# A graph layer with relations: x loaded ahead of the sources, 3000 nodes normalised in the last turn, and a fourth tile on PE in three of four turns

## Chip, core and metric

One core of a Trainium2 chip. The metric is the device time of one execution in microseconds (us); PE is the matrix engine, DVE the vector engine, ACT the scalar engine, POOL the gather engine, SP the engine that issues plain transfers.

## The reference

3125 nodes with 64 features, 103,125 edges sorted by their destination, 16 relations. Every edge takes the features of its source through the matrix of its relation; the results are summed at the destination, x is added, and each node is normalised over its features.

```python
h = x[src]
for r in range(16):
    m += (edge_type == r)[:, None] * (h @ weight[r])
out = layernorm(x + segment_sum(m, dst, 3125))   # over the 64 features, no scale
```

## The kernel before

The edges are cut into 806 tiles of 128, and 13 tiles make a group. A turn handles two groups, its first half (u = 0) and its second half (u = 1); there are 31 turns, numbered 0 to 30 (`LAST`). Turns 0, 1 and 30 are written out, turns 2 to 29 are a loop whose body is two turns, an even and an odd one.

The features of the sources come into `rows` in two ways. POOL gathers a tile with one indirect transfer (`rows<-x_parts,gidx`, L338) from `x_parts`, a copy of x in DRAM that is split into bf16 parts. PE builds the other tiles itself: DVE and ACT write a one-hot matrix `pick` over all nodes (25 columns of nodes; DVE takes 20 of them at L537, ACT five at L423 and L429), and PE multiplies it with the split x, 25 products for a tile (L766, `fetch_own`, into `own`). PE builds four of the 13 tiles of a first half. Of a second half it builds four in odd turns and three in even ones, where POOL gathers the fourth (L334). `cut_width` sets how many columns the picks have: 516 for four tiles, 384 for three.

`aggregate` (L804) then sums the tiles into `agg`, 39 products with one-hot tiles (`onehot`, DVE L604) over node and relation. ACT copies the sums out (`take_agg`, L402), PE multiplies them with the weights (`relate`, L817), ACT copies again (`take_rel`, L446), PE transposes (`turn_rel`, L824) and DVE adds four pieces to `outT` (`add_rel`, L621). PE works in this order in turn i:

```python
fetch_own(i, 1); relate(i - 1); aggregate(i, 0)
turn_rel(i - 1); fetch_own(i + 1, 0); aggregate(i, 1)
```

Since edges are sorted by destination, late turns touch late nodes. In the last turn, x is centred in place (L629, L631), transposed by PE (L842) and added to `outT` by DVE (L646); behind the last `turn_rel`, PE transposes the whole of `outT` back (L914) in four pieces (`YCUT`), and each goes through square, sum, variance, root, reciprocal and multiply (L522 to L680) and is stored by SP (L299).

At the start, ACT issues the loads of x (L361) on its queue and SP those of the sources, destinations and types. ACT and DVE split x into three bf16 parts (L366, L554, L370, L558), SP writes `x_parts` (L280), and POOL's first gather waits for that.

Of the kernel before, what the change touches and what calls it, by code (L numbers as in the profile page):

```python
# [5 lines left out]
def gnn_resnorm(nc, x, src, dst, etype, weight, out):  # L6
# [15 lines left out]
    N, D = x.shape  # L22
# [5 lines left out]
    FEWER = 3  # L28
    LATE = GT - 3
# [35 lines left out]
    YCUT = (0, 8, 16, 21, NB)  # L65
    YT = len(YCUT) - 1
    YB = 8
# [8 lines left out]
    with ctx:  # L76
# [26 lines left out]
        far = sb("far", [G, GT])  # L103
# [32 lines left out]
        y, sq = x_sb, x_rest  # L136
# [17 lines left out]
        g_ramp = sb("g_ramp", [P, NB, NP])  # L154
# [16 lines left out]
        xT_done, xT_taken = sem("xT_done"), sem("xT_taken")  # L171
# [11 lines left out]
        y_ready, out_done = sem("y_ready"), sem("out_done")  # L183

        g_prep, g_setT, g_set, g_w_in = sem("g_prep"), sem("g_setT"), sem("g_set"), sem("g_w_in")
# [10 lines left out]
        def group_loop(eng, body, first=0, last=LAST + 1):  # L196

            assert LAST % 2 == 0
# [21 lines left out]
        def cut_width(u, odd):  # L220

            return CUTW[u] if own_count(u, odd) == OWN[u] else FEWER * P // CUT
# [10 lines left out]
        def y_bank(n):  # L233

            bank = (own[0], own[1], own[2], rel)[n]
            k = YCUT[n + 1] - YCUT[n]
            return bank[0:NP, 0:k * D].rearrange("p (b d) -> p b d", d=D)
# [4 lines left out]
        def go_general(eng):  # L242
# [4 lines left out]
            return eng.If(v > 0)  # L247

        @block.sync
        def _(sp):  # L250
# [15 lines left out]

            load(src_i, src, src_in, row(src))
# [14 lines left out]
            def turn(i, odd):  # L282
                spread_sources(i, 0)
                spread_sources(i, 1)
# [7 lines left out]
            group_loop(sp, turn, first=2)  # L292
            with go_general(sp):
                sp.dma_start(g_w[:, :, :], weight.rearrange("r k d -> k r d")).then_inc(g_w_in, 16)
            for n in range(YT):
                b0, b1 = YCUT[n], YCUT[n + 1]
                sp.wait_ge(y_ready, n + 1)
                for p0, p1 in PARTS:
                    sp.dma_start(out.rearrange("(p b) d -> p b d", b=NB)[p0:p1, b0:b1, :], y[p0:p1, b0:b1, :]).then_inc(out_done, 16)  # L299
# [3 lines left out]
        def _(pool):  # L303
# [13 lines left out]
            pool.memset(outT[:, :], 0.0).then_inc(out_zeroed, 1)  # L317

# [4 lines left out]
            def fetch(i, u, odd):  # L323
# [9 lines left out]
                if own_count(u, odd) == FEWER:  # L333
# [8 lines left out]
            def turn(i, odd):  # L342
                fetch(i, 0, odd)
                fetch(i, 1, odd)
            group_loop(pool, turn)

            with go_general(pool):
                pool.iota(g_ramp[:, :, :], pattern=[[1, NB], [NB, NP]], base=0, channel_multiplier=0,
# [8 lines left out]
        def _(act):  # L357
            for n in range(2):
                b0, b1 = XHALF[n], XHALF[n + 1]
                for p0, p1 in PARTS:  # L360
                    act.dma_start(x_sb[p0:p1, b0:b1, :], x.rearrange("(p b) d -> p b d", b=NB)[p0:p1, b0:b1, :]).then_inc(x_in[n], 16)  # L361

# [9 lines left out]
            act.wait_ge(srcT_done, 1)  # L372
            iv = idx[:, :].rearrange("p (g j) -> p j g", j=GT)
            for n, (j0, j1) in enumerate(((0, 8), (8, GT))):
                act.activation(iv[:, j0:j1, :], own[n][:, 0:(j1 - j0) * G].rearrange("p (j g) -> p j g", g=G), ACT.Copy).then_inc(idx_done, 1)
            act.wait_ge(idx_done, 2)

# [6 lines left out]
            def narrow_sources(i, u, odd):  # L384
# [4 lines left out]
                w = cut_width(u, odd)  # L389
# [18 lines left out]
            def act_picks(i, u, part, odd):  # L408
# [12 lines left out]
                if part < 2:  # L421
                    for b in range(b0, b1):
                        last = act.activation(away[:, b, 0:CUT * cut_width(u, odd)].rearrange("p (c w) -> p c w", c=CUT), src_h[u][:, :, 0:cut_width(u, odd)], ACT.Abs,  # L423
                                              bias=node_neg[:, VPICK + b:VPICK + b + 1])
                    last.then_inc(away_ready, 1)
                else:
                    act.wait_ge(away_ready, part - 1 if is_first(i) else i * 4 + (2 * u + part - 3))
                    for b in range(b0, b1):
                        last = act.activation(pick[u][:, VPICK + b, 0:CUT * cut_width(u, odd)], away[:, b, 0:CUT * cut_width(u, odd)], ACT.Relu, bias=one[:, :], scale=-1.0)  # L429
# [3 lines left out]
            def take_pair(i, u, k, odd):  # L433
# [3 lines left out]
                n = min(2, own_count(u, odd) - 2 * k)  # L437
# [16 lines left out]
            act_picks(0, 0, 2, False)  # L454
            act_picks(0, 0, 3, False)
# [4 lines left out]
            narrow_sources(1, 0, True)  # L460
            act_picks(1, 0, 0, True)
            take_pair(0, 0, 0, False)
            act_picks(1, 0, 1, True)
            take_pair(0, 0, 1, False)
# [7 lines left out]
            def turn(i, odd, more=True):  # L472
                if more and not is_first(i):
                    narrow_sources(i + 1, 0, not odd)
                if not is_first(i):
                    take_agg(i - 1, 1)
                if more and not is_first(i):
                    act_picks(i + 1, 0, 0, not odd)
                if has_own(i, 1):
                    take_pair(i, 1, 0, odd)  # L480
# [450 lines left out]
```

## Time and profile before

| what | us |
|---|---|
| median of 3 runs | 767.24 (767.16 to 768.2) |
| the profiled execution's own time | 768.61 |
| its span, from the first to the last instruction | 766.8 |
[...]

In the rows below, a timeline row gives start, duration, engine, line, operation, output and input with their shapes, the number of instructions, and in brackets the idle time before the first of them and what ended it. The duration of several instructions reaches from the start of the first to the end of the last. PEld is the loading of weights, which overlaps the products.

### The profile page before, as it was taken

The numbers are of one execution on the slowest core, as the hardware profiler recorded it, in microseconds if no ns is written. First come the engines' busy times: TensorE is split into PE (matmuls) and PEld (weight loads), VectorE is DVE, ScalarE is ACT, GpSimd is POOL, SyncE is SP. The second block draws the span as 40 slices with busy tenths as digits, with TensorE's granted clock in tenths as the row PEclk, the third lists the DMA queues.
The fourth block names the chain that finished last, engine by engine and source line by source line (L and its number), as shares of the span: only waits on it lengthen the run. The fifth ranks groups of instructions, "written<-read, shape, count | busy, mean of one in ns | idle before, by whom it ended". The sixth has DMA issues, their size and how long they took to land.

```text
span 766.8 us, 25286 instructions
## 1 busy us (share of the span) xinstructions
PE 688.8 (90%) x8746; PEld 668.3 (87%) x8747; DVE 655.5 (85%) x2201; ACT 628.4 (82%) x1217; POOL 555.2 (72%) x591
## 2 busy tenths in 40 slices
PE   2779999999999999989998998999989999999955
PEld 1579999999999999989898998999989899998955
DVE  5998898989899898988989889798989989889814
ACT  5678988989898898988888897898988889897713
POOL 3777777777777777777777777777777777777760
PEclk9979999999999999999999999999999999999975
DMA  8322222222222222222222322322322222321111
GB/s 209 89 70 81 80 72 80 80 67 79 81 75 70 81 81 65 81 77 68 82 79 66 82 79 65 82 73 71 82 68 76 82 70 74 82 76 54 52 50 43
DMA packets 29901, 58.93 MB, mean 77 GB/s; under 512 B 11656, under 2 KB 11906, under 8 KB 29882
## 3 DMA queue, kind: packets, MB, share of 16 engines
q0 software_dynamic: 18464, 37.85, 17.9%
q1 hardware_dynamic: 11110, 20.02, 9.4%
q10 hardware_dynamic: 308, 0.80, 0.5%
q8 instruction: 12, 0.20, 0.1%
q14 instruction: 7, 0.06, 0.0%
HBM read 56.23 MB, written 2.40 MB: 76 GB/s over the span
## 4 chain that ended last, share of the span: by engine, by line
PE 55%; POOL 18%; issue 10%; ACT 7%; DMA 5%; DVE 4%; ACTq 1%; POOLq 0%; DVEq 0%
PE own L766 42%; POOL rows L338 17%; PE agg L804 8%; DMA rows<-x_parts,gidx 4%; PE rel L817 4%; ACT pick L429 3%; DVE pick L537 2%; ACT away L423 1%; DMA x_sb<-in_x 1%; POOL rows L334 1%; ACT rows L439 1%; PE own L914 1%; PE own L842 0%; ACT rows L438 0%; ACT gidx L382 0%
## 5 line engine op out<-in xcount | busy, mean ns | idle before, releaser
L338 POOL DMA_INDIRECT rows<-x_parts,gidx x558 | 530.9, 951 | 181.1 <-issue 163.3
L766 PE MATMUL own<-xp,pick 125*128 125x192 bf16 x5725 | 490.9, 247 | 24.1 <-ACT pick L429 11.3
L766 PEld LDWEIGHTS own<-xp,pick 125*128 125x128 bf16 x5725 | 473.3, 98 | 37.6 <-issue 31.8
L537 DVE TENSOR_SCALAR pick<-src_h,node 125x516 bf16<-125x516 f16 (+1 forms) x1220 | 459.4, 456 | 36.8 <-ACT src_h L390 36.8
L423 ACT ACTIVATE away<-src_h,node_neg 125x516 bf16<-125x516 f16 (+1 forms) x305 | 192.5, 693 | 9.0 <-PE own L766 7.4
L429 ACT ACTIVATE pick<-away,one 125x516 bf16<-125x516 bf16 (+1 forms) x305 | 192.1, 697 | 0.0
L804 PE MATMUL agg<-onehot,rows 128*128 128x112 bf16 x2418 | 136.8, 216 | 36.7 <-DMA rows<-x_parts,gidx 27.3
L804 PEld LDWEIGHTS agg<-onehot,rows 128*128 128x128 bf16 x2418 | 126.8, 100 | 42.3 <-issue 40.2
L604 DVE TENSOR_SCALAR onehot<-ramp,krel 128x112 bf16<-128x112 bf16 x806 | 148.9, 261 | 0.0
L438 ACT ACTIVATE rows<-own 128x384 bf16<-128x384 f32 x122 | 57.4, 470 | 78.2 <-PE own L766 77.8
L402 ACT ACTIVATE aggT<-agg 64x512 f32<-64x512 f32 x124 | 72.9, 588 | 20.5 <-PE agg L804 19.0
L394 ACT ACTIVATE agg<-zeros 128x1024 f32<-128x1024 bf16 x64 | 65.8, 1028 | 2.0
L621 DVE TENSOR_TENSOR outT<-outT,rel 64x32 f32 x124 | 22.3, 180 | 50.1 <-PE rel L824 37.5
L817 PE MATMUL rel<-w_pair,aggT 128*128 128x64 f32 x496 | 60.1, 275 | 0.0
L817 PEld LDWEIGHTS rel<-w_pair,aggT 128*128 128x128 f32 x496 | 58.4, 193 | 0.0
L390 ACT ACTIVATE src_h<-src_b 125x516 f16<-125x516 int32 (+1 forms) x61 | 36.7, 601 | 0.1
L439 ACT ACTIVATE rows<-own 128x128 bf16<-128x128 f32 x122 | 32.4, 266 | 0.0
L334 POOL DMA_INDIRECT rows<-x_parts,gidx x16 | 15.1, 946 | 4.9 <-issue 4.9
L382 ACT ACTIVATE gidx<-idx 128x13 int32 (+1 forms) x62 | 13.1, 211 | 6.8 <-DMA rows<-x_parts,gidx 6.7
L646 DVE TENSOR_TENSOR outT<-outT,own 64x500 f32<-64x500 f32 (+1 forms) x7 | 6.4, 971 | 8.9 <-PE own L842 8.8
L446 ACT ACTIVATE rel_rows<-rel 128x64 f32<-128x64 f32 x31 | 7.0, 226 | 3.9 <-PE rel L817 3.9
L747 PE MATMUL own<-ident,src_f 62*128 62x62 f32 x13 | 1.6, 313 | 8.7 <-DVE src_f L550 8.7
(67 smaller groups left out, 89.1 us busy)
## 6 DMA issues: line engine op xcount, KB each, us to landing
src_b<-in_src SPq DMA_DIRECT2D x61, 258.0 KB
rows<-x_parts,gidx POOLq DMA_INDIRECT x577, 2.4
x_parts<-xp SPq DMA_DIRECT2D x1, 728.0 KB
x_parts<-xp SPq DMA_DIRECT2D x1, 672.0 KB
out<-x_sb SPq DMA_DIRECT2D x2, 224.0 KB
x_sb<-in_x ACTq DMA_DIRECT2D x1, 364.0 KB
x_sb<-in_x ACTq DMA_DIRECT2D x1, 336.0 KB
src_i<-in_src SPq DMA_DIRECT2D x1, 312.0 KB
```

Of the source, the lines that this page charges most:

```text
L338: pool.indirect_dma_start(rows[:, u, j, :], None, x_parts, bass.IndirectOffsetOnAxis(ap=gidx[:, u, j:j + 1], axis=0)).then_inc(rows_in[u] ...
L394: act.activation(agg[u][:, :, :], zeros[:, :].rearrange("p (h k) -> p h k", h=2), ACT.Copy).then_inc(agg_copied[u], 1)
L402: act.activation(aggT[q * D:(q + 1) * D, :, u, :], agg[u][q * D:(q + 1) * D, :, :].rearrange("d h (n r two) -> d r (h n) two", r=RQ, two=2 ...
L423: last = act.activation(away[:, b, 0:CUT * cut_width(u, odd)].rearrange("p (c w) -> p c w", c=CUT), src_h[u][:, :, 0:cut_width(u, odd)], A ...
L429: last = act.activation(pick[u][:, VPICK + b, 0:CUT * cut_width(u, odd)], away[:, b, 0:CUT * cut_width(u, odd)], ACT.Relu, bias=one[:, :], ...
L438: act.activation(rows[:, u, 2 * k:2 * k + n, 0:SPLIT * D], pair[:, 0:n, 0:SPLIT * D], ACT.Copy).then_inc(own_rows[u], 1)
L439: act.activation(rows[:, u, 2 * k:2 * k + n, SPLIT * D:RP * D], pair[:, 0:n, 0:D], ACT.Copy).then_inc(own_rows[u], 1)
L537: v.tensor_scalar(pick[u][:, b, 0:CUT * cut_width(u, odd)], src_h[u][:, :, 0:cut_width(u, odd)], node[:, b:b + 1], None, ALU.is_equal).the ...
L604: last = v.tensor_scalar(onehot[:, u, j, :], ramp[:, :, 0:R], krel[:, bass.ds(i * (2 * GT) + (u * GT + j), 1)], None, ALU.is_equal)
L766: return nc.tensor.matmul(own_slot(u, h), pick[u][:, b, h * P:(h + 1) * P], xp[:, b, 0:SPLIT, :].rearrange("p s d -> p (s d)"), start=(b = ...
L804: last = nc.tensor.matmul(agg[u][:, int(j >= HALF[1]), bass.ds(at[j], KEYS)], rows[:, u, j, s * D:(s + 2) * D], onehot[:, u, j, :], start= ...
L817: last = nc.tensor.matmul(rel[:, 0:D], aggT[:, q, :, :].rearrange("d u n -> d (u n)"), w_pair[:, q, :], start=(q == 0), stop=(q == RQ - 1))
```

## The change

Both halves of x are loaded ahead of the sources, the first by ACT's queue and the second by SP's. ACT reads the source indices out of PE's bank after its first picks are begun, and DVE casts the sources after the split of x and the destinations after its first picks.

The loop body is four turns instead of two (`CYCLE`; `kind` is the turn's number modulo four). PE builds four tiles of the second half in all turns but those of kind 0, eight turns in all; there POOL still gathers the fourth.

Nodes 0 to 2999 are normalised in the last turn. Their x is loaded a second time in another order of nodes (125 rows of 24 columns, and the last 125 nodes as one more column). In the last turn ACT centres x with 25 activations, PE puts x into three banks with products by the identity, and adds `outT` to the same banks with 24 products as soon as turn 29 is added. ACT and DVE then normalise three pieces of eight columns, and SP stores them. The last turn's two halves go through the weights separately (`relate_first`, `relate_last`), the second one straight into the transposed form, and only the last 125 nodes are normalised behind them. A test in the prologue sends the program to its slow general path if the last turn touches a node below 3000. `y` has memory of its own.

```diff
+    CYCLE = 4
...
-    YCUT = (0, 8, 16, 21, NB)
+    YCUT = (0, 8, 16, 24, NB)
     YT = len(YCUT) - 1
+    EARLY = YT - 1
+    EB = YCUT[EARLY]
+    SETTLED = EB * NP
...
-        y, sq = x_sb, x_rest
+        y, sq = sb("y", [NP, NB, D]), x_rest
...
+            assert LAST % CYCLE == 2
             for i in range(first, 2):
-                body(i, i % 2 == 1)
-            with eng.Fori(1, LAST // 2) as k:
-                body(k * 2, False)
-                body(k * 2 + 1, True)
+                body(i, i)
+            with eng.Fori(0, LAST // CYCLE) as k:
+                for n in range(2, CYCLE + 2):
+                    body(k * CYCLE + n, n % CYCLE)
             if last > LAST:
-                body(LAST, False)
-        def own_count(u, odd):
-            return OWN[u] if u == 0 or odd else FEWER
+                body(LAST, LAST % CYCLE)
+        def own_count(u, kind):
+            return FEWER if u == 1 and kind == 0 else OWN[u]
+        def next_kind(kind):
+            return (kind + 1) % CYCLE
...
+        def load_x(eng, n):
+            b0, b1 = XHALF[n], XHALF[n + 1]
+            for p0, p1 in PARTS:
+                eng.dma_start(x_sb[p0:p1, b0:b1, :], x.rearrange("(p b) d -> p b d", b=NB)[p0:p1, b0:b1, :]).then_inc(x_in[n], 16)
...
+            load_x(sp, 1)
             load(src_i, src, src_in, row(src))
             spread_sources(0, 0)
             load(dst_i, dst, dst_in, row(dst))
...
+            group_loop(sp, turn, first=2, last=LAST)
+            sp.wait_ge(rest_done, 2)
+            for p0, p1 in PARTS:
+                sp.dma_start(x_sb[p0:p1, 0:EB, :], x[0:SETTLED, :].rearrange("(p b) d -> p b d", b=EB)[p0:p1, :, :]).then_inc(x_again, 16)
+                sp.dma_start(x_sb[p0:p1, EB, :], x[SETTLED + p0:SETTLED + p1, :]).then_inc(x_again, 16)
+            turn(LAST, LAST % CYCLE)
+            ov = out[0:SETTLED, :].rearrange("(p b) d -> p b d", b=EB)
+            def store(n, done):
+                b0, b1 = YCUT[n], YCUT[n + 1]
+                for p0, p1 in PARTS:
+                    if b1 <= EB:
+                        sp.dma_start(ov[p0:p1, b0:b1, :], y[p0:p1, b0:b1, :]).then_inc(done, 16)
+                    else:
+                        sp.dma_start(out[SETTLED + p0:SETTLED + p1, :], y[p0:p1, EB, :]).then_inc(done, 16)
+            for n in range(EARLY):
+                sp.wait_ge(y_ready, n + 1)
+                store(n, out_done)
...
+            load_x(act, 0)
...
+            narrow_sources(0, 0, 0)
+            act.wait_ge(const_set, 5)
+            act_picks(0, 0, 0, 0)
+            act.wait_ge(srcT_done, 1)
+            iv = idx[:, :].rearrange("p (g j) -> p j g", j=GT)
+            for n, (j0, j1) in enumerate(((0, 8), (8, GT))):
+                act.activation(iv[:, j0:j1, :], own[n][:, 0:(j1 - j0) * G].rearrange("p (j g) -> p j g", g=G), ACT.Copy).then_inc(idx_done, 1)
+            act.wait_ge(idx_done, 2)
             group_indices(0, 0)
-            narrow_sources(0, 0, False)
-            act.wait_ge(const_set, 5)
-            act_picks(0, 0, 0, False)
-            act_picks(0, 0, 1, False)
+            act_picks(0, 0, 1, 0)
...
+            def center_x():
+                act.wait_ge(x_mean_done, 2)
+                for b in range(NB):
+                    last = act.activation(x_sb[:, b, :], x_sb[:, b, :], ACT.Identity, bias=x_mean[:, b:b + 1])
+                last.then_inc(x_centered, 1)
...
+            for n in range(EARLY):
+                square(n, (y_done, n + 1), sq_done)
+                if n >= 1:
+                    root(n - 1, (var_done, n), std_done)
+            root(EARLY - 1, (var_done, EARLY), std_done)
+            take_rel_first()
+            take_last()
...
+            dve.wait_ge(src_in, 64)
+            v.tensor_copy(src_f[:, :], src_i[:, :]).then_inc(src_cast, 1)
+            dve.wait_ge(const_set, 5)
+            picks(0, 0, 0)
             dve.wait_ge(dst_in, 64)
             step(v.tensor_copy(dst_f[:, :], dst_i[:, :]))
...
+            def mean_x():
+                dve.wait_ge(x_again, 64)
+                v.tensor_reduce(x_mean[:, :], x_sb[:, :, :], AX.X, ALU.add).then_inc(x_mean_done, 1)
+                dve.wait_ge(x_mean_done, 1)
+                v.tensor_scalar(x_mean[:, :], x_mean[:, :], -1.0 / D, None, ALU.mult).then_inc(x_mean_done, 1)
...
+                    mean_x()
...
+                    for n in range(EARLY):
+                        variance(n, sq_done, sqsum_done, var_done)
+                        if n >= 1:
+                            finish(n - 1, std_done, rstd_done, y_ready)
+                    finish(EARLY - 1, std_done, rstd_done, y_ready)
+                    add_rel(i, more=False)
...
+                    if j == FEWER and own_count(u, kind) == FEWER:
+                        pe.wait_ge(fourth_in, (i // CYCLE + 1) * 16 if isinstance(i, int) else i * (16 // CYCLE) + 16)
...
+            def relate_first():
+                pe.wait_ge(agg_copied[0], LAST * 3 + 3)
+                pe.wait_ge(rel_added, LAST * 4)
+                for q in range(RQ):
+                    last = nc.tensor.matmul(rel[0:2 * SPAN, 0:D], aggT[:, q, 0, :], w_pair[:, q, :], start=(q == 0), stop=(q == RQ - 1))
+                last.then_inc(rel_ready, 1)
+            def turn_first():
+                pe.wait_ge(rel_taken, LAST + 1)
+                nc.tensor.transpose(rel[0:D, D:D + 2 * SPAN], rel_rows[0:2 * SPAN, :], ident[0:2 * SPAN, 0:2 * SPAN]).then_inc(relT_ready, 1)
+            def relate_last():
+                pe.wait_ge(agg_copied[0], (LAST + 1) * 3 + 1)
+                pe.wait_ge(agg_copied[1], LAST * 3 + 3)
+                for q in range(RQ):
+                    last = nc.tensor.matmul(agg[0][0:D, 0, 0:2 * SPAN], w_pair[:, q, :], aggT[:, q, 1, :], start=(q == 0), stop=(q == RQ - 1), skip_group_check=True)
+                last.then_inc(last_ready, 1)
...
+            def add_x(n):
+                b0, b1 = YCUT[n], YCUT[n + 1]
+                nc.tensor.matmul(y_bank(n), ident[0:NP, 0:NP], x_sb[:, b0:b1, :], start=True, stop=False, skip_group_check=True)
+            def add_messages(n, done):
+                b0, b1 = YCUT[n], YCUT[n + 1]
+                for b in range(b0, b1):
+                    nodes = outT[:, 0:SETTLED].rearrange("d (p b) -> d b p", b=EB)[:, b, :] if b < EB else outT[:, SETTLED:N]
+                    last = nc.tensor.matmul(y_bank(n)[:, b - b0, :], nodes, ident[0:D, 0:D],
+                                            start=False, stop=(b == b1 - 1), skip_group_check=True)
+                last.then_inc(done, 1)
...
+                if not more:
+                    pe.wait_ge(x_centered, 1)
+                    for u in range(2):
+                        pe.wait_ge(own_rows[u], (own_turns(LAST, u) + 1) * 4)
+                    for n in range(EARLY):
+                        add_x(n)
+                aggregate(i, 0, kind, window_starts(i, 0))
                 turn_rel(i - 1)
                 if more:
-                    fetch_own(i + 1, 0, not odd)
+                    fetch_own(i + 1, 0, next_kind(kind))
                 else:
-                    transpose_x(0, 3)
-                aggregate(i, 1, odd, window_starts(i, 1))
+                    pe.wait_ge(rel_added, 4 * LAST)
+                    for n in range(EARLY):
+                        add_messages(n, y_done)
+                    relate_first()
+                aggregate(i, 1, kind, window_starts(i, 1), more)
                 if not more:
-                    transpose_x(3, XT)
-                    relate(i)
-                    turn_rel(i)
+                    turn_first()
+                    relate_last()
             group_loop(pe, turn, last=LAST)
...
+            for n in range(EARLY, YT):
+                add_x(n)
+                add_messages(n, y_done)
```

## Rows read from the trace of the kernel before

**Rows 1.** POOL's gathers, by tile: duration min/median/max in ns, first and last start.

```profile
L338 POOL DMA_INDIRECT rows<-x_parts,gidx x558: 940/945/2412, 20.7 to 744.1; - x186
```

**Rows 2.** The page's transfers: count, KB each, median us from issue to landing.

```profile
rows<-x_parts,gidx POOLq DMA_INDIRECT x577, 2.4
```

**Rows 3.** PE in order of time, from 81 to 217 us.

```profile
81.94 6.36 PE L766 MATMUL own<-xp,pick 125*128 125x192 bf16 x75 [0.52 <-ACT pick L429]
...
171.77 6.36 PE L766 MATMUL own<-xp,pick 125*128 125x192 bf16 x75 [0.55 <-ACT pick L429]
...
190.62 2.10 PE L804 MATMUL agg<-onehot,rows 128*128 128x112 bf16 x39
193.40 8.41 PE L766 MATMUL own<-xp,pick 125*128 125x192 bf16 x100 [0.68 <-issue]
...
205.78 8.41 PE L766 MATMUL own<-xp,pick 125*128 125x192 bf16 x100 [0.18 <-issue]
214.03 2.09 PE L804 MATMUL agg<-onehot,rows 128*128 128x112 bf16 x39
216.68 0.50 PE L766 MATMUL own<-xp,pick 125*128 125x192 bf16 x4 [0.55 <-ACT pick L429]
```

**Rows 4.** Stretches: length, busy us (count) of PE, PEld, DVE, ACT, POOL; PEclk, DMA, GB/s.

```profile
171.77:216.68 44.91, 43.06 (x566) 42.25 (x566) 40.63 (x140) 39.83 (x79) 33.95 (x37) 1.00 0.27 76
306.64:352.89 46.25, 43.22 (x565) 42.27 (x566) 40.70 (x140) 40.04 (x79) 34.97 (x38) 1.00 0.28 75
722.54:766.80 44.26, 27.91 (x237) 26.09 (x237) 18.51 (x46) 12.26 (x26) 17.55 (x17) 0.71 0.16 46
...
60.00:120.00 60.00, 58.03 (x758) 57.07 (x756) 53.51 (x185) 52.45 (x102) 45.37 (x49) 1.00 0.30 81
...
467.80:471.30 3.50, 3.44 (x26) 3.32 (x27) 2.45 (x7) 3.15 (x6) 2.78 (x3) 0.51 0.44 104
```

**Rows 5.** PE in order of time: an aggregate that waits, and products after 467 us.

```profile
329.14 0.61 PE L804 MATMUL agg<-onehot,rows 128*128 128x112 bf16 x9 [1.88 <-DMA rows<-x_parts,gidx]
...
468.68 9.69 PE L766 MATMUL own<-xp,pick 125*128 125x192 bf16 x100
```

**Rows 6.** ACT in order of time: the last picks for four tiles and for three.

```profile
191.35 1.95 ACT L429 ACTIVATE pick<-away,one 125x516 bf16<-125x516 bf16 x3
...
214.77 1.62 ACT L429 ACTIVATE pick<-away,one 125x384 bf16<-125x384 bf16 x3
```

**Rows 7.** The first 60 us in order of time.

```profile
10.02 0.84 ACT L366 ACTIVATE xp<-x_sb 125x768 bf16<-125x768 f32 x1 [1.43 <-DMA x_sb<-in_x]
...
13.64 1.01 DVE L560 CAST dst_f<-dst_i 62x1664 f32<-62x1664 int32 x1
...
15.84 7.87 DVE L537 TENSOR_SCALAR pick<-src_h,node 125x516 bf16<-125x516 f16 x20 [1.19 <-ACT src_h L390]
...
43.40 3.82 PE L804 MATMUL agg<-onehot,rows 128*128 128x112 bf16 x39 [9.22 <-DVE onehot L604]
```

**Rows 8.** The last turn and what follows, in order of time.

```profile
722.54 6.35 PE L766 MATMUL own<-xp,pick 125*128 125x192 bf16 x75 [0.36 <-ACT pick L429]
...
728.73 1.92 PE L817 MATMUL rel<-w_pair,aggT 128*128 128x64 f32 x16
...
735.20 2.59 PE L842 MATMUL own<-ident,x_sb 125*64 125x125 f32 x12
...
747.73 1.21 ACT L402 ACTIVATE aggT<-agg 64x512 f32<-64x512 f32 x2 [10.24 <-PE agg L804]
...
753.38 1.11 DVE L621 TENSOR_TENSOR outT<-outT,rel 64x32 f32 x4 [1.48 <-PE rel L824]
...
763.63 0.42 DVE L680 TENSOR_TENSOR x_sb<-rel,rstd 125x256 f32<-125x256 f32 x1
```

**Rows 9.** Transfer queues from 60 to 120 us, then from 120 to 700: packets, MB, share.

```profile
q8 instruction: 6, 0.10, 0.6%
...
q1 hardware_dynamic: 7201, 13.21, 7.9%
```

More of the change, by code:

```diff
@@ L102, in gnn_resnorm @@
         reach = sb("reach", [G, GT])
-        far = sb("far", [G, GT])
+        far = sb("far", [G, GT + 2])
+        least = sb("least", [G, 1])
         shift = sb("shift", [G, GT])
@@ L233, in y_bank @@
         def y_bank(n):
-            bank = (own[0], own[1], own[2], rel)[n]
+            bank = own[n % 3]
             k = YCUT[n + 1] - YCUT[n]
@@ L406, in take_agg, with take_last, take_rel_first, act_picks @@
                 clear_agg(u)
-            def act_picks(i, u, part, odd):
+            def take_last():
+                for h in range(2):
+                    if h == 0:
+                        act.wait_ge(bank_done, 1)
+                        act.wait_ge(rel_ready, LAST)
+                    else:
+                        act.wait_ge(agg_ready[1], LAST + 1)
+                    for q in range(2):
+                        last = act.activation(aggT[q * D:(q + 1) * D, :, 1, h * SPAN:(h + 1) * SPAN],
+                                              agg[1][q * D:(q + 1) * D, h, :].rearrange("d (n r two) -> d r n two", r=RQ, two=2)[:, :, :, q],
+                                              ACT.Copy)
+                        if h == 1:
+                            last.then_inc(agg_copied[1], 1)
+                act.wait_ge(agg_copied[1], LAST * 3 + 3)
+                clear_agg(1)
+            def take_rel_first():
+                act.wait_ge(rel_ready, LAST + 1)
+                act.wait_ge(relT_ready, LAST)
+                act.activation(rel_rows[0:2 * SPAN, :], rel[0:2 * SPAN, 0:D], ACT.Copy).then_inc(rel_taken, 1)
+            def act_picks(i, u, part, kind):
                 if part == 0:
@@ L513, in _ @@
                     act.activation(g_rowsT[:, :], rel[0:D, 0:P], ACT.Copy).then_inc(g_T_taken, 1)
-            act.activation(std[:, 0:1], one[:, :], ACT.Sqrt).then_inc(table_loaded, 1)
-            act.wait_ge(table_loaded, 1)
-            for n in range(YT + 1):
-                if n < YT:
-                    b0, b1 = YCUT[n], YCUT[n + 1]
-                    act.wait_ge(y_done, n + 1)
-                    act.activation(sq[:, b0:b1, :], y_bank(n), ACT.Square).then_inc(sq_done, 1)
-                if n >= 1:
-                    b0, b1 = YCUT[n - 1], YCUT[n]
-                    act.wait_ge(var_done, n)
-                    act.activation(std[:, b0:b1], var[:, b0:b1], ACT.Sqrt).then_inc(std_done, 1)
+                for n in range(EARLY):
+                    square(n, (g_y_done, n + 1), g_sq_done)
+                    root(n, (g_var_done, n + 1), g_std_done)
+            for n in range(EARLY, YT):
+                square(n, (y_done, n + 1), sq_done)
+                root(n, (var_done, n + 1), std_done)
         @block.vector
@@ L530, in _, with picks @@
             v = nc.vector
-            def picks(i, u, odd):
+            def picks(i, u, kind):
                 dve.wait_ge(src_h_ready[u], own_turns(i, u) + 1)
@@ L620, in add_rel @@
                     o = outT[:, bass.ds(at[h], SPAN)]
-                    v.tensor_tensor(o, o, rel[0:D, D + h * SPAN:D + (h + 1) * SPAN], ALU.add).then_inc(rel_added, 1)
+                    r = rel[0:D, D + h * SPAN:D + (h + 1) * SPAN]
+                    if h >= 2 and not more:
+                        r = agg[0][0:D, 0, (h - 2) * SPAN:(h - 1) * SPAN]
+                        dve.wait_ge(last_ready, 1)
+                    v.tensor_tensor(o, o, r, ALU.add).then_inc(rel_added, 1)
             onehots(0, 0)
@@ L807, in aggregate @@
                             start=(j in HALF and s == 0), stop=(j + 1 in HALF and s == SPLIT - 1), skip_group_check=True)
+                    if j + 1 == HALF[1] and u == 1 and not more:
+                        last.then_inc(bank_done, 1)
                 last.then_inc(agg_ready[u], 1)
```

250 lines of the change are left out of this document (117 added, 133 removed).

## The prediction

> **What bounds the kernel now.** The windows view of a steady pair of turns comes first: PE is busy 43.2 of 46.25 us, DVE 40.7, ACT 40.0, POOL 35.0 [rows 4]. No engine stands out, so the order of the waits has to decide. The second view is POOL's gathers. There are 577 [rows 2], one for each tile that PE doesn't build itself; one takes 0.945 us, and the first and last starts are 20.7 and 744.1 us [rows 1]. That is 723.4 us over 576 steps, 1.256 us a step, and 0.945 of it is busy: a queue that never pauses, whose gaps don't count as busy. From 20.7 to 745.1 us the kernel can't be shorter than POOL's list.
>
> The third view is PE in order of time, to see when PE waits for that list. The loop body is two turns. From 171.77 to 216.68 us no product waits for a gather and the two turns take 44.91 us; from 306.64 to 352.89 they take 46.25, which is 37 gathers of 1.25 [rows 3, 4], and the aggregate at 329.14 us stands 1.88 us on a landing [rows 5]. So PE comes late out of the prologue, runs free at 44.9 us a pair, catches up with POOL between these stretches, and is then held to POOL's pace. The last view is the end: the last aggregate is done only when ACT's copy starts at 747.73, and behind it come the last product with the weights, transposes of the whole output and the normalisation, whose last multiply starts at 763.63 us [rows 8].
>
> **The change part by part.** *The loop.* Eight of the sixteen fourth gathers go: POOL's list loses 8 x 1.25 = 10.0 us. PE gets 25 products for each, seven times in the loop and once in the last turn. A turn with three tiles takes PE 21.63 us (171.77 to 193.40), one with four 23.28 (193.40 to 216.68) [rows 3]. Part of that is ACT's: before the second half's products PE waits for ACT's last picks, and from the aggregate to the products it is 2.78 us where three picks of 516 columns take 1.95, and 2.65 where three of 384 take 1.62 [rows 3, 6]. A four-tile turn followed by wide picks is thus 23.41. Four turns of the new body: 21.63 + 2 x 23.41 + 23.28 = 91.73 us. POOL needs 73 x 1.25 = 91.25 for them; before, two pairs at POOL's pace took 92.5. So the steady state gains 0.75 us a cycle, PE becomes the bound by half a microsecond, and the slack that it used for catching up is gone. Seven cycles are 642.1 us; before, it is 640.6 from 81.94 to 722.54 [rows 3, 8]. The loop alone gets 1.5 us *longer*. DVE's wider picks cost at most 7.87 x 132/516 = 2.0 us a turn [rows 7], and the products that wait for them start 2 us later for their own reasons (25 more products ahead); without that cover they would add up to 2.0 us to two or three turns of four.
>
> *The head.* Before, the second half of x arrives at 10.02 us; the split of x follows, then the cast of the destinations (1.01 us), and DVE's first picks start at 15.84 [rows 7]. With both halves of x ahead of the sources I expect the second at about 7 us, the split done some 1.4 us sooner (its first half can't move as far), the sources' cast behind it and the destinations' behind the picks. The picks start 2.5 us sooner; what follows (minimum, maximum, keys, second picks, one-hot tiles) has a cast and a small instruction more ahead of it, and starts 1.35 us sooner. PE's first aggregate at 43.40 waits for just that chain [rows 7]: 1.35 off. Bounds: nothing, if x lands no sooner; 2.5, if the cast is covered.
>
> *The tail.* Before, from the last turn's second-half products (722.54) to the end of the span it is 44.26 us [rows 4, 8]. After, from the same point: 100 products 8.25 (205.78 to 214.03 [rows 3], 0.16 less than the row's 8.41, an overlap that comes off the next ones too); product with the weights 1.92 - 0.16 = 1.76 [rows 8]; then three f32 products of 512 columns that put x into banks. No row shows these. Line 817 is two records for each f32 product, 16 in 1.76 us, so 0.22 us at least; the 12 f32 transposes of 125 columns take 0.2 us each [rows 8], so two passes scaled by columns are 1.65 at most. I take 0.87, about the middle, as that row stands in a half-clock stretch: 2.6 in all (0.7 to 5.0). First aggregate 1.92; transpose and DVE's four adds 1.6 (the adds are 1.11 [rows 8]). 24 products that add the messages, at 0.22: 5.3 (2.6 for one pass, 10.6 at half clock). First half's weights 1.76, last aggregate 1.92. That makes 25.1 us. No gather is late in it: POOL may begin its last 18 once turn 29's first aggregate is done, 10.9 us before the products (as 205.78 to 216.68), they take 22.5 and 2.4 to land, and are there at 14 us, where the last aggregate begins at 23. Behind it: two half copies on ACT 0.8 (two whole ones take 1.21), weights 1.8, two of the four adds 0.7, then one column of nodes instead of 25: bank, square, sum, root, reciprocal, multiply 2.2 (a multiply of four columns takes 0.42 [rows 8]; 1.5 to 4), and the write, 2.75 from the last multiply's end to the end of the span as before. Sum 33.4 us, 10.9 less than 44.26. ACT's 25 centring activations of 64 columns are 2.3 us by scaling the 0.54 of 384 columns, 13.5 by taking it whole [rows 6]; I take 4. They and the second load of x lie under the 100 products and the turns before; x is wanted at 10 us, so the upper price would cost 4 us. SP's two source loads queue behind the load of x and are wanted a turn later.
>
> *Sum.* +1.5 - 1.35 - 10.9 = -10.75 us. The profiled execution's own time is 768.61, span 766.8 and 1.8 around it, which gives 757.9; it ran 1.4 above the median of 767.24, and against that the sum gives 756.5. I say **757 us**.
>
> *A price that hangs on code size.* PE's code arrives in pieces: six, 0.10 MB, from 60 to 120 us, in which PE does 758 products and 756 weight loads, some 66 bytes for each; the list of queues from 120 to 700 us has no piece and ends at the data queue q1 [rows 4, 9]. So the two-turn body, 565 + 566 of them or 75 KB, stays where it is. The four-turn body has 2312, 153 KB. Rows show that 75 KB are kept; none shows whether 153 are. [...]
>
> **The rivals.** *First, PE stalls at every jump back: the other side.* PE being the bound, nothing pays for it. A piece takes 0.6% of 16 engines' 60 us over six, 0.96 us [rows 9], a gather 2.4 from issue to landing [rows 2]: 2.4 to 3.4 us a jump, of which 0.86 lies under ACT's picks (2.78 less the aggregate's 1.92). Left 1.5 to 2.5. [...] Six jumps: 9 to 23 us, 766 to 780, most likely 773. It turns the sign from 1.8 us a jump. For it: 153 KB is twice what was seen to stay. Against: no row shows PE waiting for code; the first pass through the body, from 81.94, keeps the pace of later ones.
>
> *Second, the tail at half clock.* Before, the granted clock is 0.71 from 722.54 on [rows 4]. The new work is denser, which speaks against it. Some 5 us more in the f32 products: 762.
>
> *Third, POOL stays the bound and its 10 us come whole.* It ends at 745.1 - 10 - 1.4 = 733.7, lands 2.4 later, some 9.5 us of tail: 746. Against it: PE's 91.73.
>
> *Fourth, fewer gathers shorten nothing.* That is in the forecast: in the loop PE uses the gain up.
>
> **How the numbers follow.** Forecast (753 to 760) 0.42; first rival 0.47, of which 0.10 within 0.2% of 767.2 and 0.37 above; second 0.08; third 0.03. 0.2% is about what a measurement of this kernel can tell from no change. Faster is 0.42 + 0.08 + 0.03 = 0.53, the same 0.10, slower 0.37. The first rival has nearly even odds and the opposite sign, so the range is wide: 753 to 777 leaves out the third rival, the forecast's lowest end and jumps of over 3.3 us, together 0.2. The forecast's own range is 753 to 760.
>
> **What would show it.** Right: turns 2 to 29 in cycles of 91.7 us, no aggregate waiting for a gather; pauses on POOL; the first aggregate near 42 us; some 33 us from the last turn's second-half products to the end. Wrong: PE idle for 3 us or more every fourth turn, with code pieces all through the loop and half clock behind it; or f32 products in the last turn that take far more than 8 us together.

## The result and the profile after

The changed kernel takes 790.76 us (median of 8 runs, 787.69 to 791.72) against 767.9 (8 runs) for the kernel before: a ratio of 1.0289, with an interval of 1.0272 to 1.0306. It is slower by 22.9 us, outside the range and on the other side of the forecast. The profiled spans are 788.7 and 766.8 us.

The page of the kernel after, first busy time and instructions of each engine, then the queue that brings the engines' code (pieces, MB, share of 16 engines), then the chain that ended last:

```profile
PE 712.4 (90%) x8970; PEld 694.4 (88%) x8971; DVE 658.4 (83%) x2195; ACT 645.0 (82%) x1244; POOL 545.7 (69%) x585
...
q8 instruction: 84, 1.38, 0.7%
...
PE 83%; issue 7%; ACT 5%; DVE 4%; DMA 1%; ACTq 0%; DVEq 0%
...
L381 POOL DMA_INDIRECT rows<-x_parts,gidx x558 | 529.4, 949 | 208.9 <-issue 156.3
L855 PE MATMUL own<-xp,pick 125*128 125x192 bf16 x5925 | 512.0, 249 | 44.2 <-issue 37.9
```

The same queue on the page of before:

```profile
q8 instruction: 12, 0.20, 0.1%
```

PE now waits 37.9 us for "issue" ahead of its products, which is idle time that the profile puts down to no other engine (5.6 us before), and there are 84 pieces of code against 12. No aggregate of a turn waits for a gather any longer: POOL has stopped being the bound, as forecast.

PE and one row of ACT in order of time, kernel after: the first aggregate, answering to [rows 7], the first products of turn 2, and the first jump back (the end of turn 5 and the beginning of turn 6), answering to [rows 3]:

```profile
41.62 3.73 PE L893 MATMUL agg<-onehot,rows 128*128 128x112 bf16 x39 [9.23 <-DVE onehot L687]
...
79.94 8.42 PE L855 MATMUL own<-xp,pick 125*128 125x192 bf16 x100 [0.85 <-ACT pick L486]
...
168.73 2.09 PE L893 MATMUL agg<-onehot,rows 128*128 128x112 bf16 x39
169.46 1.95 ACT L486 ACTIVATE pick<-away,one 125x516 bf16<-125x516 bf16 x3
174.09 10.08 PE L855 MATMUL own<-xp,pick 125*128 125x192 bf16 x100 [3.27 <-issue]
...
196.63 2.09 PE L893 MATMUL agg<-onehot,rows 128*128 128x112 bf16 x39
199.32 0.90 PE L855 MATMUL own<-xp,pick 125*128 125x192 bf16 x9 [0.61 <-issue]
```

From the aggregate to the products it is 5.36 us at the jump and 2.69 one turn later, with no jump between. ACT's last picks are no cause: they start at 169.46 and take 1.95, so they are done 2.7 us before the products begin. The windows behind the jump (columns as in [rows 4]):

```profile
174.09:177.50 3.41, 3.41 (x26) 3.27 (x27) 3.41 (x10) 1.44 (x3) 2.78 (x3) 0.61 0.41 109
177.50:184.00 6.50, 6.50 (x76) 6.46 (x75) 5.51 (x22) 2.50 (x5) 4.77 (x6) 0.94 0.19 54
```

After the pause the granted clock is 0.61 of full speed on the mean of 3.4 us (0.50, half clock, from 174.9 on), and the hundred products take 9.91 us to the next operation instead of 8.25.

The last turn, PE, its weight loads and ACT in order of time, kernel after, answering to [rows 8]; and its stretches, the second and third of line 954 alone (PE and PEld, PEclk, DMA, GB/s):

```profile
746.24 8.41 PE L855 MATMUL own<-xp,pick 125*128 125x192 bf16 x100 [0.67 <-issue]
748.63 6.08 ACT L538 ACTIVATE x_sb<-x_sb,x_mean 125x64 f32<-125x64 f32 x25 [0.23 <-DVE x_mean L730]
756.25 2.79 PE L947 MATMUL own<-x_sb,ident 125*125 125x512 f32 x6
762.38 12.09 PE L954 MATMUL own<-ident,outT 64*125 64x64 f32 x48 [1.32 <-DVE outT L708]
776.30 3.35 PE L893 MATMUL agg<-onehot,rows 128*128 128x112 bf16 x39
784.39 0.40 PE L947 MATMUL own<-x_sb,ident 125*125 125x64 f32 x2 [2.66 <-issue]
```

```profile
746.24:788.70 42.46, 34.14 (x286) 31.64 (x286) 11.79 (x42) 18.69 (x53) 10.39 (x11) 0.81 0.14 39
...
762.38:765.30 2.92, 2.92 (x12) 2.92 (x12) 1.00 0.00 0
765.30:774.40 9.10, 9.10 (x38) 8.98 (x37) 0.50 0.07 18
```

The span splits into three. Turn 2 starts at 79.94 instead of 81.94 us [rows 3]: -2.0. From there to the last turn's second-half products it is 666.3 us (to 746.24) instead of 640.6 [rows 3, 8]: +25.7. From them to the end it is 42.46 instead of 44.26 [rows 4]: -1.8. Together +21.9, the difference of the spans. Nearly all of the loop's excess lies at its six jumps back. There the aggregate and the products are 5.36, 5.59, 5.78, 5.48, 5.51 and 5.50 us apart, 16.5 more than six times the 2.78 of [rows 3], and the hundred products behind each pause take 9.57 to 9.91 us instead of 8.25, 8.9 more in all: 25.4 us, or 4.2 a jump. Less these excesses, each of the seven cycles takes 91.6 us.

### The profile page after: what moved, and what is told of

Read it like the earlier page. It is cut to its first block, busy times and chain, and to the rows that moved or that the text cites. A ratio compares the mean times of both kernels' runs of the same rounds, so it can differ in the third digit from the quotient of the medians.

```text
span 788.7 us, 25591 instructions
## 1 busy us (share of the span) xinstructions
PE 712.4 (90%) x8970; PEld 694.4 (88%) x8971; DVE 658.4 (83%) x2195; ACT 645.0 (82%) x1244; POOL 545.7 (69%) x585
## 3 DMA queue, kind: packets, MB, share of 16 engines
q8 instruction: 84, 1.38, 0.7%
## 4 chain that ended last, share of the span: by engine, by line
PE 83%; issue 7%; ACT 5%; DVE 4%; DMA 1%; ACTq 0%; DVEq 0%
PE own L855 63%; PE agg L893 12%; PE rel L908 5%; ACT pick L486 4%; DVE pick L619 2%; PE own L954 2%; DMA x_sb<-in_x 1%; ACT rows L496 1%; PE own L947 0%; PE rel L936 0%; DVE onehot L687 0%; DVE src_f L675 0%; PE rel L916 0%; DVE xp L638 0%; DVE tmin L646 0%
## 5 line engine op out<-in xcount | busy, mean ns | idle before, releaser
L381 POOL DMA_INDIRECT rows<-x_parts,gidx x558 | 529.4, 949 | 208.9 <-issue 156.3
L855 PE MATMUL own<-xp,pick 125*128 125x192 bf16 x5925 | 512.0, 249 | 44.2 <-issue 37.9
L855 PEld LDWEIGHTS own<-xp,pick 125*128 125x128 bf16 x5925 | 496.5, 99 | 57.0 <-issue 51.2
L619 DVE TENSOR_SCALAR pick<-src_h,node 125x516 bf16<-125x516 f16 (+1 forms) x1220 | 470.4, 465 | 24.0 <-ACT src_h L424 20.3
L480 ACT ACTIVATE away<-src_h,node_neg 125x516 bf16<-125x516 f16 (+1 forms) x305 | 197.0, 708 | 7.1 <-PE own L855 5.5
L486 ACT ACTIVATE pick<-away,one 125x516 bf16<-125x516 bf16 (+1 forms) x305 | 196.4, 710 | 0.0
L893 PE MATMUL agg<-onehot,rows 128*128 128x112 bf16 x2418 | 132.4, 215 | 9.2 <-DVE onehot L687 9.2
L708 DVE TENSOR_TENSOR outT<-outT,rel 64x32 f32 x122 | 21.9, 180 | 80.5 <-PE rel L936 66.1
L908 PE MATMUL rel<-w_pair,aggT 128*128 128x64 f32 x480 | 57.7, 273 | 0.0
L954 PE MATMUL own<-ident,outT 64*125 64x64 f32 x50 | 12.5, 434 | 1.3 <-DVE outT L708 1.3
L954 PEld LDWEIGHTS own<-ident,outT 64*125 64x125 f32 x50 | 12.2, 336 | 1.6 <-DVE outT L708 1.5
```

The lines of the kernel that those rows point to most:

```text
L381: pool.indirect_dma_start(rows[:, u, j, :], None, x_parts, bass.IndirectOffsetOnAxis(ap=gidx[:, u, j:j + 1], axis=0)).then_inc(rows_in[u] ...
L480: last = act.activation(away[:, b, 0:CUT * cut_width(u, kind)].rearrange("p (c w) -> p c w", c=CUT), src_h[u][:, :, 0:cut_width(u, kind)], ...
L619: v.tensor_scalar(pick[u][:, b, 0:CUT * cut_width(u, kind)], src_h[u][:, :, 0:cut_width(u, kind)], node[:, b:b + 1], None, ALU.is_equal).t ...
L855: return nc.tensor.matmul(own_slot(u, h), pick[u][:, b, h * P:(h + 1) * P], xp[:, b, 0:SPLIT, :].rearrange("p s d -> p (s d)"), start=(b = ...
L893: last = nc.tensor.matmul(agg[u][:, int(j >= HALF[1]), bass.ds(at[j], KEYS)], rows[:, u, j, s * D:(s + 2) * D], onehot[:, u, j, :], start= ...
L908: last = nc.tensor.matmul(rel[:, 0:D], aggT[:, q, :, :].rearrange("d u n -> d (u n)"), w_pair[:, q, :], start=(q == 0), stop=(q == RQ - 1))
```

## The experiments

The theory: PE's four-turn body isn't kept, and each jump back makes PE wait for its code. The rivals: the work itself is what costs (25 more products and wider picks in eight turns), or the last turn. Four kernels ran on one chip (the kernel before took 768.81 us there), four more on another (770.42); each ratio is to the kernel before on the same chip.

**Only the code longer** (e2_code_only). The kernel before, with its loop body written out for four turns; gathers, picks and products are as before.

```diff
-            with eng.Fori(1, LAST // 2) as k:
-                body(k * 2, False)
-                body(k * 2 + 1, True)
+            with eng.Fori(0, LAST // 4) as k:
+                for n in range(2, 6):
+                    body(k * 4 + n, n % 2 == 1)
```

> The kernel before with its loop body written out for four turns instead of two, the same instructions in the same order otherwise. Theory code: six waits at the jumps of 2.7 + 1.4 us each; PE's free pair is 44.9 us, so the loop is 7 x 89.8 + 6 x 4.1 = 653 us instead of 640.6, about 780 us, the slack against POOL taking the rest. Rival work: the work is unchanged, so 768 us, no change.

Measured: 776.77 us, 1.0097 (1.0068 to 1.0126). PE in order of time at the first jump back, and further down its waits (total, count, longest), e2_code_only:

```profile
169.65 2.09 PE L804 MATMUL agg<-onehot,rows 128*128 128x112 bf16 x39
175.53 6.69 PE L766 MATMUL own<-xp,pick 125*128 125x192 bf16 x59 [3.79 <-issue]
```

```profile
PE own L766 <- issue: 38.0, 50, 3.8
...
PE agg L804 <- DMA rows<-x_parts,gidx: 4.8, 2, 2.6
```

The length of the code alone brings the pauses, 5.88 us from the aggregate to the products at this one. They cost 8 us in all here (spans 774.8 and 766.8) and 25 in the changed kernel, because this kernel had slack to pay with. The same list of the kernel before has the waits for gathers that this one lost:

```profile
PE agg L804 <- DMA rows<-x_parts,gidx: 27.3, 20, 4.6
...
PE own L766 <- issue: 5.6, 20, 0.7
```

Of 27.3 us of waiting for gathers 4.8 are left; the pauses stand where that waiting stood.

**The same work without a jump on PE** (e4_straight_pe). The changed kernel, with PE's 28 turns written out; the other engines keep their loops.

```diff
+            if eng.engine == PE_ENG:
+                for i in range(2, LAST):
+                    body(i, i % CYCLE)
+            else:
+                with eng.Fori(0, LAST // CYCLE) as k:
+                    for n in range(2, CYCLE + 2):
+                        body(k * CYCLE + n, n % CYCLE)
```

> The changed kernel with PE's 28 turns of the loop written out one behind the other, no jump back on PE; the other engines keep their loops. Theory code, where only the jump to code that is not there costs and code in sequence comes in time: cycles of 91.7 us, pieces all through, 25 us less, about 766 us. Rival streaming (any code that has to come in costs): 790 us or more, with waits spread over the turns. Rival work: 791 us.

Measured: 762.09 us, 0.9909 (0.9887 to 0.993). PE where the first jump was, e4_straight_pe, then the code queue of its whole span:

```profile
168.48 2.08 PE L897 MATMUL agg<-onehot,rows 128*128 128x112 bf16 x39
171.28 8.41 PE L859 MATMUL own<-xp,pick 125*128 125x192 bf16 x100 [0.71 <-issue]
```

```profile
q8 instruction: 75, 1.23, 0.7%
```

The gap is 2.80 us again. The loop's part takes 639.8 us (79.88 to 719.65) against 666.3 with jumps. Code still arrives through the whole run, 75 pieces, and costs nothing that can be seen: fetching code in a straight line brings no wait of over 0.7 us here, each jump back over 153 KB one of 3.27 to 3.70. The work itself, the first of the rivals, is excluded as the cause. A second instruction queue, q14, brings 41 pieces in the changed kernel and 7 in the one before; here it brings 42 and nothing is lost, so the code on that queue isn't the cause either. Of PE's waits, and from its last operations, e4_straight_pe:

```profile
PE own L859 <- issue: 24.4, 58, 0.7
```

```profile
755.70 0.43 PE L951 MATMUL own<-x_sb,ident 125*125 125x64 f32 x2 [0.75 <-DVE outT L712]
```

Waits for "issue" of up to 0.7 us thus belong to this work without any jump. In the changed kernel the pauses are the six waits of 3.27 to 3.70 us, 20.7 of the 37.9. The expectation was 25 us less; the span is shorter by 28.7, 26.5 of it in the loop and 2.1 behind it, where the wait ahead of the last 125 nodes is 0.75 us instead of 2.66.

```diff
-            with eng.Fori(0, LAST // CYCLE) as k:
+            with (nc.Fori(0, LAST // CYCLE, engines=[PE_ENG], hint_back_edge=True) if eng.engine == PE_ENG else eng.Fori(0, LAST // CYCLE)) as k:
```

> [...] Theory code (PE waits for its code at each of six jumps back, 2.7 us longer than for ACT's picks, and then runs 3.4 us at half clock, 1.4 us more): gaps from the aggregate to the products after a jump fall from 5.5 to 2.8 us, no half clock behind them, 25 us less, about 766 us. Rival work (the longer loop comes from the extra products and from what they push on PE, ACT and DVE, and the code pieces are harmless): no change, 791 us.

Measured: 769.84 us, 1.0011 (1.0001 to 1.002). PE in order of time at the first jump back and behind the loop, e1_hint:

```profile
169.42 2.09 PE L893 MATMUL agg<-onehot,rows 128*128 128x112 bf16 x39
172.35 4.88 PE L855 MATMUL own<-xp,pick 125*128 125x192 bf16 x57 [0.83 <-ACT pick L486]
...
722.38 0.99 PE L855 MATMUL own<-xp,pick 125*128 125x192 bf16 x10 [0.69 <-issue]
725.70 9.18 PE L855 MATMUL own<-xp,pick 125*128 125x192 bf16 x90 [2.33 <-issue]
...
764.66 0.65 PE L947 MATMUL own<-x_sb,ident 125*125 125x64 f32 x2 [2.48 <-issue]
```

The pauses in the loop are gone (2.93 us from the aggregate to the products), and it takes 641.7 us (80.66 to 722.38), the 642.1 of the prediction. Code arrives all the same, 79 pieces in the whole run, and what the hint does about it no trace tells. But now there is a pause behind the loop: ten products into the last turn PE waits 2.33 us and then runs at half clock (0.50 from 725.70 to 729.00), so that its hundred products take 12.33 us instead of 8.25. The expectation missed that; from the same point to the end it is 47.3 us, 7 more than in e4_straight_pe.

**A shorter body** (e6_three_turns). The changed kernel with three turns in the loop's body, one of them with a gathered fourth tile, and the last turn but one written out behind the loop.

```diff
-    CYCLE = 4
+    CYCLE = 3
...
-            with eng.Fori(0, LAST // CYCLE) as k:
+            with eng.Fori(0, (LAST - 3) // CYCLE) as k:
...
+            body(LAST - 1, (LAST - 1) % CYCLE)
...
```

> The changed kernel with a loop body of three turns, in one of which POOL gathers the fourth tile of the second half: some 1860 instructions of PE, 120 KB by the 66 bytes of the pieces, between the 75 KB that stay and the 153 KB that don't. If the body stays in the store: no pieces in the loop, cycles at POOL's 55 x 1.25 = 68.75 us, 763 us. If it doesn't: eight jumps of 4.1 us each less the half microsecond of slack a cycle, about 790 us.

Measured: 801.95 us, 1.041 (1.0394 to 1.0426). PE in order of time at its first jump back, e6_three_turns, then the code queue, then the stretch of one pass through the body (columns as in [rows 4]):

```profile
145.76 2.09 PE L897 MATMUL agg<-onehot,rows 128*128 128x112 bf16 x39
151.65 10.07 PE L859 MATMUL own<-xp,pick 125*128 125x192 bf16 x100 [3.80 <-issue]
```

```profile
q8 instruction: 90, 1.47, 0.8%
```

```profile
298.64:371.17 72.53, 67.20 (x860) 65.85 (x861) 61.25 (x210) 60.06 (x118) 51.47 (x56) 0.97 0.29 72
```

The body is 860 products and 861 loads of weights, an estimated 114 KB at the prediction's 66 bytes each; the expectation's 1860 and 120 KB are too high. Even 114 KB aren't kept. At eight jumps the gaps are 5.47 to 5.98 us, 23.7 more than eight times 2.78, and the hundred products behind them take 9.56 to 11.12 us, 16.2 more than eight times 8.25: 39.9 us, or 5.0 a jump. The expectation took 4.1 a jump, which is 7 of the 12 us by which 790 was too low. The shorter body loses more than the longer one, because it jumps more often and each jump costs no less.

**The head and the last turn alone** (e3_two_turns). The changed kernel with a body of two turns, three and four own tiles by turns as before.

```diff
-    CYCLE = 4
+    CYCLE = 2
...
```

> The changed kernel with a loop body of two turns and, as before, the fourth tile of even turns' second halves gathered by POOL: the head and the tail of the change alone. Theory code: no piece of code in the loop, pairs at POOL's 46.25 us, the head's 2 us gained on POOL's list, and a tail of about 10 us behind the last aggregate; with the 24 f32 products at half clock 12 us long, 762 us (756 to 765). Rival work, that the new head and tail themselves bring the loss: 785 us or more.

Measured: 764.11 us, 0.9942 (0.9922 to 0.9962), with 13 pieces of code. The waits for gathers are back, e3_two_turns:

```profile
PE agg L893 <- DMA rows<-x_parts,gidx: 16.5, 16, 1.9
```

Head and tail together gain 4.5 us (0.0058 of 767.9), where the prediction had 12.2 (for a loop that PE bounds; here POOL's list bounds it). The wait ahead of the last 125 nodes is there with the short body too; PE in order of time, e3_two_turns:

```profile
757.76 0.40 PE L947 MATMUL own<-x_sb,ident 125*125 125x64 f32 x2 [3.02 <-issue]
```

**The head alone** (e7_head_only). The kernel before with the new order of loads and casts and nothing else.

```diff
...
+            load_x(sp, 1)
             load(src_i, src, src_in, row(src))
...
-            dve.wait_ge(src_in, 64)
-            v.tensor_copy(src_f[:, :], src_i[:, :]).then_inc(src_cast, 1)
...
+            dve.wait_ge(src_in, 64)
+            v.tensor_copy(src_f[:, :], src_i[:, :]).then_inc(src_cast, 1)
+            dve.wait_ge(const_set, 5)
+            picks(0, 0, False)
             dve.wait_ge(dst_in, 64)
...
```

> The kernel before with the head of the change alone: the order of the first loads, and of ACT's and DVE's first steps. Theory: the loop is at POOL's pace, and POOL's first gather starts 1.8 us sooner, so 1.8 us less, 767. Rival, that the loads collide and nothing comes of it: 768.8, no change.

Measured: 767.67 us against 770.42, 0.9962 (0.9949 to 0.9976): 2.9 us by the ratio, 1.8 at the least. The first aggregate stands at 41.46 us instead of 43.40 [rows 7].

**Nodes in blocks of 125 neighbours** (e5_blocks, e8_two_blocks). In the changed kernel a column of 125 nodes takes every 24th, so the weights that PE loads for a message product lie 96 bytes apart. Here they are neighbours. e5_blocks is e4_straight_pe with this, e8_two_blocks is e3_two_turns with it.

```diff
...
-            ov = out[0:SETTLED, :].rearrange("(p b) d -> p b d", b=EB)
+            ov = out[0:SETTLED, :].rearrange("(b p) d -> p b d", p=NP)
...
-                    nodes = outT[:, 0:SETTLED].rearrange("d (p b) -> d b p", b=EB)[:, b, :] if b < EB else outT[:, SETTLED:N]
+                    nodes = outT[:, b * NP:(b + 1) * NP]
```

> The kernel with PE's turns written out, and one thing more: the 3000 nodes of the last turn are taken in blocks of 125 neighbours instead of every 24th node, in the second load of x, in the weights that PE loads from the sums, and in the stores. Rival clock (they are long because PE is at half clock): 12 us again, 762 us. Rival stores: short pieces of 256 bytes in the loads and stores, of which the early ones lie under PE's work, eat part of it: 757 us.

> The changed kernel with the two-turn body and with blocks of neighbours in the last turn. Theory stride: the 24 products give back 6.9 us, but here POOL's last gather lands near 746 us, so the last aggregate moves only from 749.7 to about 745.5 and the whole by 4 us, 760 us. Rival clock: 764 us, no change.

Measured: e5_blocks 758.82 us, 0.9856 (0.9841 to 0.9871), the fastest of all versions; e8_two_blocks 762.38, 0.9895 (0.988 to 0.991). PE in order of time, e5_blocks, its stretches of line 958 alone (PE, PEld, PEclk, DMA, GB/s), and the durations of its weight loads (ns, min/median/max):

```profile
735.59 7.71 PE L958 MATMUL own<-ident,outT 64*125 64x64 f32 x48 [1.32 <-DVE outT L712]
743.24 1.97 PE L920 MATMUL rel<-w_pair,aggT 128*64 128x64 f32 x16
```

```profile
735.59:738.50 2.91, 2.91 (x27) 2.91 (x27) 0.99 0.00 0
738.50:743.24 4.74, 4.74 (x24) 4.62 (x22) 0.50 0.00 0
```

```profile
L958 PEld LDWEIGHTS own<-ident,outT x50: 180/186/329, 735.6 to 752.3; 64*125 64x125 f32 x50
```

The same line in the kernel after has

```profile
L954 PEld LDWEIGHTS own<-ident,outT x50: 180/343/343, 762.4 to 784.8; 64*125 64x125 f32 x50
```

With neighbours the 24 products take 7.65 us instead of 12.02. Each is two records (instructions in the trace). At full clock a record then comes every 0.11 us (27 in 2.91) and at half clock every 0.20 (24 in 4.74); with the 96-byte step it was 0.24 at either clock (12 in 2.92, 38 in 9.10). So the step between weights set the time in the changed kernel, and the clock sets it once the step is gone. The first expectation's theory of the step thus holds, but its 5.1 us left out the half clock, and its 755 us was 4 too low. e8_two_blocks is 3.6 us below e3_two_turns by the ratios, where 4 were expected.

## Why the prediction was wrong

**The step that failed** is the one headed "a price that hangs on code size": it asked whether 153 KB stay, found no row, and left their price out of the sum. They don't stay. The code alone, with unchanged work, brings the pauses (e2_code_only), and the same work without the jump has none (e4_straight_pe). The first rival was right in place, mechanism and sign, and had the larger single chance (0.47 against 0.42), yet the published time followed the forecast, whose sign rested on a size that no row supported. That a jump back to code that isn't kept makes PE wait was the author's assumption there, shown by no row. The runs show it: each jump back of the changed kernel waits 3.27 to 3.70 us, and at the jump back over 75 KB the products follow the aggregate after 2.65 us (214.03 to 216.68 [rows 3]). A body of 1721 products and loads isn't kept either (e6_three_turns), and each of its jumps waits 3.38 to 3.89 us.

**The rival's price was too small.** It put 1.5 to 2.5 us on a pause, from a transfer's time less what lies under ACT's picks, and in its upper end 1.28 on the clock behind it. The 1.28 is one case of before, behind a wait of 1.94 us for a gather: the granted clock is 0.51 from 467.80 to 471.30 us [rows 4], and the hundred products there take 9.69 us instead of 8.41 [rows 3, 5]. That a pause at a jump brings the same was an assumption, which no row of before shows. Most likely it had 16 us for six jumps. Measured are 2.75 (16.5 in six) and 1.49 (8.9 in six): 25.4 us. Its upper end, 23, was below that too, and with the tail as well the time lies above the top of the range, 777.

**The tail was mis-sized by 9 us**, 42.46 against 33.4. The terms up to the messages were right to a tenth: 8.25 for the hundred products, 1.76 for the weights, 2.62 for putting x into banks (forecast 2.6), 1.92, 1.59. Then 24 message products were taken at 0.22 us each, 5.3 in all, and took 12.02 (762.38 to 774.40), 6.7 more, and more even than the 10.6 that the prediction gave for half clock. The step between the weights does it, as e5_blocks shows. A nearer row than the ones used was there in the trace of before. It is line 914, whose weights lie 100 bytes apart, first in the list of its durations, then in order of time:

```profile
L914 PEld LDWEIGHTS own<-ident,outT x21: 303/327/328, 754.6 to 759.2; 64*125 64x125 f32 x21
```

```profile
754.55 5.16 PE L914 MATMUL own<-ident,outT 64*125 64x64 f32 x21 [1.30 <-DVE outT L621]
```

Its 21 records take 5.16 us, 0.246 each; 48 of them are 11.8 us. The granted clock is 0.51 there, so the row gave the price and not its cause. The last aggregate was taken at full clock, 1.92, and took 3.28 (the granted clock is 0.50 from 765.3 to 779), 1.4 more. The rest, 0.9, came behind the last aggregate: from 779.58 to the end it is 9.1 us against 8.25 forecast. PE waits 2.66 us there ahead of the last 125 nodes, where the program jumps past the code of the general path; what lies around the wait was cheaper than forecast. That this wait is the jump's is argued from its place only: it is 2.48 us in e1_hint, 3.02 in e3_two_turns and 0.75 in e4_straight_pe, whose PE has no loop and which there waits for DVE's last add alone. No run took the jump itself away, and the kernel before, which has a loop on PE and such a jump too, shows no wait of that size: its products start 0.06 us behind DVE's last add (754.49 [rows 8] to 754.55). So the cause of this wait stays open. The second rival, half clock in the tail, thus came true in part, at the place where denser work was held against it.

**What held.** The loop without pauses: 642.1 forecast, 641.7 in e1_hint, 639.8 in e4_straight_pe. "PE becomes the bound": no aggregate of the loop waits for a gather, and POOL pauses (37.2 us of waiting for ACT's indices instead of 4.0). The head: 1.35 forecast, 1.78 at the first aggregate (41.62 against 43.40), inside its bounds. ACT's centring took 6.08 us instead of 4 and stayed under the products, as forecast. The third rival is excluded: with the pauses gone the loop is 0.8 us shorter than before, not 10.

**What the change is worth without its loss.** By the ratios, in us of 767.9: the head 2.9 (e7_head_only), the new last turn 1.5 more (e3_two_turns), the fourth tile on a PE that doesn't jump 2.5 more (e4_straight_pe), the nodes in blocks 4.1 more (e5_blocks): 11.1 in all. By the intervals the head is uncertain by 1 us and each of the other steps by about 2, so that the new last turn's 1.5 can't be told from nothing. Of the fourth tile's 2.5, 2.3 are the wait ahead of the last 125 nodes, 3.02 us in e3_two_turns and 0.75 in e4_straight_pe; so the tile itself seems to bring next to nothing, as the fourth rival had it. The six jumps and what hangs on them cost 29 (from e4_straight_pe's 0.9909 to 1.0289).

## What to carry to other kernels

Before a loop body is made longer, compare its size with the largest that a trace shows to be kept; where the new size is above that, price every jump back as a pause plus the slow stretch behind it (2.75 and 1.49 us in the changed kernel), and put it into the sum unless a row excludes it. A PE that waits for another engine absorbs much of such pauses (six cost 8 us in e2_code_only, with work that had waited 27.3 us for gathers before); one that has just been made the bound pays them whole (25.4 us in the changed kernel). For a new operation look for the row with the same shape, type *and* step between elements, not only the same size.

## What the runs showed of the hardware

- A PE body of 75 KB is kept (no pieces from 120 to 700 us before [rows 9]); bodies of 114 and 153 KB aren't (90 and 84 pieces, and waits of 3.27 to 3.89 us at every jump back of e6_three_turns and the changed kernel); in between nothing was tried. The sizes are estimates at the prediction's 66 bytes an instruction. In the changed kernel's loop from 217 to 720 us there are 58 pieces of 16.4 KB (1.38 MB over 84), 11.1 for a cycle of 96.0 us (174.09 to 270.11), more than the body's 9.3 pieces (153 KB): by this count all of it is fetched again in every cycle.
- With the hint the jump back costs next to nothing (2.93 us from the aggregate to the products), and behind the loop there are 2.33 us of waiting and a half-clock stretch instead (e1_hint, 0.50 from 725.70 to 729.00 us).
- A weight load of 125 f32 columns takes 343 ns (median) when they lie 96 bytes apart, at full clock and at half (kernel after, line 954, up to 765.2 us and from 765.5 on). When they are neighbours it takes 180 to 186 at full clock and up to 329 at half (e5_blocks, line 958).
- PE's granted clock fell to 0.50 at 765.3 us in the changed kernel and at 738.5 in e5_blocks, each time in the middle of an unbroken row of small f32 products, with PE busy since the row's start, ahead of which it had been idle for 1.32 us: a busy PE was no sign there that the clock would hold. Whether these products or the idle time ahead of them brought it down wasn't tried.
